# An indirect gather that adds onto edge rows already in SBUF, in place of a VectorE addition, in a four-layer GNN kernel

**Trace summary.** One profiled execution on the slowest core, in us unless ns is written; L12 is line 12 of the kernel. 1 busy time (PEld: TensorE's weight loads), 2 busy tenths in 40 slices (PEclk: granted clock), 3 DMA queues, 4 the chain that ended last, 5 costly groups with the idle time before them and its releaser, 6 DMA issues.

```text
span 4502.6 us, 73107 instructions
## 1 busy us (share of the span) xinstructions
PE 3067.1 (68%) x12255; PEld 2075.0 (46%) x12256; DVE 2921.8 (65%) x8899; ACT 982.5 (22%) x3628; POOL 2834.8 (63%) x2906
## 2 busy tenths in 40 slices
PE   5888866777785577777636666537667765766675
PEld 5777753333335233333524444316555553555553
DVE  5222237777778677777862222268888886888787
ACT  0000002222223222222310000014444442222222
POOL 3777776777771577777017777716666652666664
PEclk7555556666659666666855555568988887888888
DMA  2221114333340333333112112113333322333332
GB/s 68 52 52 52 52 40 112 104 105 104 105 92 0 100 105 104 104 104 104 6 28 52 52 52 53 49 52 88 90 89 91 90 76 72 89 88 89 87 89 75
DMA packets 288760, 339.79 MB, mean 75 GB/s; under 512 B 63778, under 2 KB 226780, under 8 KB 288732
## 3 DMA queue, kind: packets, MB, share of 16 engines
q0 software_dynamic: 107520, 250.80, 20.6%
q1 hardware_dynamic: 181212, 88.70, 6.9%
HBM read 324.53 MB, written 14.71 MB: 75 GB/s over the span
## 4 chain that ended last, share of the span: by engine, by line
POOL 32%; issue 22%; PE 15%; DVE 13%; DMA 11%; ACT 4%; DVEq 2%; POOLq 1%; ACTq 0%; SPq 0%
POOL rings L403 32%; DMA rings<-h_table,idx 7%; PE bank L636 5%; DMA rings<-kv_table,idx 3%; PE bank L735 3%; ACT arena L530 2%; DVE Y L994 1%; PE bank L677 1%; PE bank L651 1%; DVE arena L1153 1%; PE bank L579 1%; DVE arena L903 1%; PE bank L705 1%; DVE rings L1116 1%; PE bank L698 1%
## 5 line engine op out<-in xcount | busy, mean ns | idle before, releaser
L403 POOL DMA_INDIRECT rings<-h_table,idx x1968 | 1865.3, 948 | 903.6 <-issue 802.4
L403 POOL DMA_INDIRECT rings<-kv_table,idx x928 | 930.6, 1003 | 614.6 <-issue 348.2
L636 PE MATMUL bank<-rings 128*128 128x256 f32 x2080 | 1022.6, 613 | 361.5 <-ACT rings L456 202.4
L903 DVE TENSOR_TENSOR arena<-bank,arena 128x256 f32 (+2 forms) x1504 | 577.2, 384 | 986.5 <-PE bank L579 437.3
L579 PE MATMUL bank<-rings 128*128 128x128 f32 x1856 | 722.8, 494 | 319.7 <-DMA rings<-h_table,idx 267.0
L636 PEld LDWEIGHTS bank<-rings 128*128 128x128 f32 x2080 | 469.2, 274 | 913.9 <-DVE arena L903 702.6
L579 PEld LDWEIGHTS bank<-rings 128*128 128x128 f32 x1856 | 468.0, 313 | 517.4 <-DMA rings<-h_table,idx 376.3
L456 ACT ACTIVATE rings<-rings 128x128 f32<-128x128 f32 x1040 | 321.1, 309 | 823.4 <-DVE rings L976 816.1
L976 DVE TENSOR_TENSOR rings<-rings 128x128 f32<-128x128 f32 x1040 | 306.4, 295 | 216.7 <-DMA rings<-h_table,idx 206.3
L705 PE MATMUL bank<-arena,rings 128*128 x1888 | 308.0, 313 | 151.6 <-ACT rings L517 151.6
L735 PE MATMUL bank<-arena,rings 128*128 128x137 f32 (+1 forms) x1856 | 318.6, 339 | 115.5 <-DVE arena L1153 63.4
(11 more groups left out here) (186 smaller groups left out, 2919.0 us busy)
## 6 DMA issues: line engine op xcount, KB each, us to landing
rings<-in_edge_attr SPq DMA_DIRECT2D x1040, 64.0 KB, 1.9
rings<-h_table,idx POOLq DMA_INDIRECT x1968
rings<-kv_table,idx POOLq DMA_INDIRECT x928
kv_table<-arena SPq DMA_DIRECT2D x2, 3200.0 KB, 11.1
h_table<-H SPq DMA_DIRECT2D x3, 1600.0 KB, 7.3
h_table<-arena SPq DMA_DIRECT2D x1, 1600.0 KB, 7.1
out<-X SPq DMA_DIRECT2D x1, 1536.0 KB, 6.9
wrel<-in_L_gnn_weight SPq DMA_DIRECT2D x2, 512.0 KB, 5.5
```

What stands on the lines that cost most here:

```text
L403: nc.gpsimd.indirect_dma_start(out=ring[:, s, :], out_offset=None, in_=table, in_offset=bass.IndirectOffsetOnAxis(ap=idx[:, par, k:k + 1], ...
L636: nc.tensor.matmul(bank[k][:, 0:SEG], ring_xe[:, s, :], ring_oh2[:, s, :], start=True, stop=True)\
L903: v.tensor_tensor(a, bank[(per * par + k) % 8][:, 0:width], a, ALU.add).then_inc(ev(ph + ".added"), 1)
```

**Old kernel.**

| what | value |
|---|---|
| median of three runs | 4516.75 us |
| the profiled execution's time | 4502.63 us |
| its span in the profile | 4502.6 us |
| TensorE busy | 3067.1 us (68%) |
| VectorE busy | 2921.8 us (65%) |
| GpSimd busy | 2834.8 us (63%) |
| ScalarE busy | 982.5 us (22%) |
| chain that ended last | POOL 32%, issue 22%, PE 15%, DVE 13%, DMA 11%, ACT 4% |

**Task.**

```python
def _rgcn_edge_conv(h, xe, src, dst, etype, w, rt, b):
    m = jax.nn.relu(h[src] + xe)
    n = h.shape[0]
    seg = etype * n + dst
    sums = jax.ops.segment_sum(m, seg, num_segments=R * n)
    cnt = jax.ops.segment_sum(jnp.ones((m.shape[0],), m.dtype), seg, num_segments=R * n)
    mean = sums / jnp.maximum(cnt, 1.0)[:, None]
    hr = mean.reshape(R, n, -1)
    out = jnp.einsum('rnd,rdo->no', hr, w)
    return out + h @ rt + b

for l in range(2):
    h = _rgcn_edge_conv(h, xe, src, dst, edge_type, weight[l], root[l], bias[l])
    h = _batch_norm(h, bn_gamma[l], bn_beta[l])
    ...
```

**Patch.** In the two relational layers the gather writes to `ring_xe` with `compute_op=ALU.add`, so that it adds the table's rows onto the edge rows that lie there. Before the eight gathers of a half GpSimd therefore also waits for the half's eight edge loads. VectorE's addition is gone, and ScalarE's ReLU waits for the gather itself. `ring_g` is no longer used in these layers. The edge loads are as before.

```diff
--- before.py
+++ after.py
@@ -190,7 +190,7 @@
                 return 16 * (hv > 0) + hv * H8
             if event == "added":
                 return hv if stage in ATTS else 8 * (hv > 0) + hv * (H8 if stage in RELS else H4)
-            if event in ("msg_sum", "msg_made"):
+            if event == "msg_made":
                 return hv * H8 * (stage in RELS)
             if event == "logits":
                 return 2 * hv * (stage in ATTS)
@@ -397,12 +397,18 @@
                         pool.wait_ge(ev(ph + ".rhs_made"), at(ph + ".rhs_made", h - 1))
                     else:
                         pool.wait_ge(ev(ph + ".step_done"), at(ph + ".step_done", H8 * h + H8))
+                    if ph in RELS:
+                        for k in range(H8):
+                            pool.wait_ge(xe_in[par * H8 + k], edge_rows_seen(ph, i + 1, par))
                     pool.sem_inc(ev("pool_turns"), 1)
                     for k in range(H8):
                         s = par * H8 + k
-                        nc.gpsimd.indirect_dma_start(
-                            out=ring[:, s, :], out_offset=None, in_=table,
-                            in_offset=bass.IndirectOffsetOnAxis(ap=idx[:, par, k:k + 1], axis=0)).then_inc(gath[s], 16)
+                        onto = bass.IndirectOffsetOnAxis(ap=idx[:, par, k:k + 1], axis=0)
+                        if ph in RELS:
+                            nc.gpsimd.indirect_dma_start(out=ring_xe[:, s, :], out_offset=None, in_=table, in_offset=onto,
+                                                         compute_op=ALU.add).then_inc(gath[s], 16)
+                        else:
+                            nc.gpsimd.indirect_dma_start(out=ring[:, s, :], out_offset=None, in_=table, in_offset=onto).then_inc(gath[s], 16)
                 halves(pool, halves_of[ph], half)
 
 
@@ -449,19 +455,19 @@
             for l, ph in enumerate(("rel0", "rel1")):
                 prep = gather_indices(ph, srcB)
 
-                def relus(h, par):
+                def relus(h, i, par):
                     for k in range(H8):
                         s = par * H8 + k
-                        act.wait_ge(ev(ph + ".msg_sum"), at(ph + ".msg_sum", H8 * h + k + 1))
+                        act.wait_ge(gath[s], gathers_seen(ph, i + 1, par))
                         act.activation(ring_xe[:, s, :], ring_xe[:, s, :], ACT.Relu).then_inc(ev(ph + ".msg_made"), 1)
 
                 prep(0, 0, 0)
                 with act.Fori(0, HALVES_B // 2) as i:
                     prep(2 * i + 1, i, 1)
-                    relus(2 * i, 0)
+                    relus(2 * i, i, 0)
                     prep(2 * i + 2, i + 1, 0)
-                    relus(2 * i + 1, 1)
-                relus(HALVES_B - 1, 0)
+                    relus(2 * i + 1, i, 1)
+                relus(HALVES_B - 1, HALVES_B // 2, 0)
                 act.wait_ge(ev(ph + ".added"), at(ph + ".added", 8 + SB))
 
                 def node_block(n, i, par):
@@ -971,9 +977,6 @@
                     dve.wait_ge(ev(ph + ".step_done"), at(ph + ".step_done", step + 1))
                     v.tensor_scalar(ring_oh2[:, s, :], iota_key[:, :, :].rearrange("p r n -> p (r n)"), locB[:, bass.ds(step, 1)], None, ALU.is_equal)\
                         .then_inc(ev(ph + ".hot_made"), 1)
-                    dve.wait_ge(gath[s], gathers_seen(ph, i + 1, par))
-                    dve.wait_ge(xe_in[s], edge_rows_seen(ph, i + 1, par))
-                    v.tensor_tensor(ring_xe[:, s, :], ring_g[:, s, :], ring_xe[:, s, :], ALU.add).then_inc(ev(ph + ".msg_sum"), 1)
                 woven(ph, acc1, blkB, NBB, SEG, H8, produce)
                 for j in range(3):
                     dve.wait_ge(ev(f"{ph}.row{j}"), at(f"{ph}.row{j}", 16))
```

**Effect.** The edit cost 13.5% of the run time.

The changed kernel takes 5122.35 us (5117.06 to 5135.84), against 4514.22 us for the kernel before in the same comparison: a ratio of 1.1354, 95% interval 1.1326 to 1.1382. The forecast, 4665 us with a range to 4930 us, had the direction right and the size wrong by a factor of four: +608 us and not +150 us.

The account below looks back on a forecast made before the run. The prediction took GpSimd's gather stream to set the pace in the relational layers, with a two-half ring loop almost without slack. It summed 4517 + 98 (edge load) + 52 (later landing) to about 4665 us, range 4550 to 4930 us.

Parts of the forecast that it names:

- 98 us for the edge load: Relational layers' ring loop: waiting for the last slot's edge load adds 1.5 us to each of 65 loops, about 98 us.
- 52 us for a later landing: Relational layers' ring loop: an adding gather lands about 0.8 us later, over 65 loops 52 us.
- GpSimd's gather stream sets the pace: Relational layers: gathers of 0.944 us, each followed by about 0.3 us of issue time, set the pace; VectorE waits for them.
- VectorE's addition, 306.4 us busy: Relational layers: 1040 additions, 306.4 us in all, lie behind each gather, outside GpSimd's stream; removing them shortens only a latency.
- The loop over two halves of the ring: Relational layers: the 20 us loop from addition through index copy to GpSimd's later half already closes with almost no slack.
- Gathers land some 8 us behind their issue: Relational layers: the gathers' long landing, some 8 us after issue, may be a backlog that drains while GpSimd waits.
- The rival in which a backlog drains: Relational layers: loop absorbs the edge load, lighter VectorE ends steps sooner, about 4480 us; chance of over 0.5% faster 0.08.
- If an adding gather costs GpSimd more than 1.25 us a piece: Side case, relational layers: if GpSimd or DMA engines need over 1.25 us per adding gather, each 0.2 us over costs 208 us.
- The gather's own time on GpSimd, left at 0.944 us in the sum: Relational layers: the sum took a gather as 0.944 us on GpSimd, with no term for the adding form's extra time.

**Why the direction was right and the size wrong.**

The main cause: GpSimd's own instruction for an indirect gather takes 1.540 us (median) when it adds, where the plain one takes 0.944 us. These gathers were already issued back to back at a pitch of 1.25 us through both relational layers, with an 0.30 us gap behind each and never a longer one. The pitch is now 1.84 us, and 1040 x 0.596 = 620 us; the two layers' gather streams grew by 310.8 + 312.1 = 622.9 us, and the kernel by 608 us. With the addition in the gather alone, into the gather's own buffer, with VectorE's addition kept and no wait for edge loads, the kernel took 5123.59 us. With everything of the change but the adding (plain gathers over the edge rows, after the edge wait, no VectorE addition), it took 4519.68 us, 11 us over the kernel before. Two runs thus put the whole loss on the adding.

That the time rose as forecast was luck in part: the two terms that were summed, 98 us for the edge load and 52 us for a later landing, came to nothing, and the rise came from a cost that the sum had left out.

TensorE's clock is not the cause, though it fell. At 700 to 1340 us its granted share was 0.65 before and 0.50, the lower level of 1.2 GHz, in the changed kernel, and the mean matmul of the relational layers went from 613 to 712 ns. But no half of gathers after a layer's first waited for that work: the gap ahead of it stayed at 0.30 us.

Point by point:

- **GpSimd's gather stream sets the pace: right.** The kernel slowed by what its instructions grew, and the gaps between them stayed at 0.30 us.
- **VectorE's addition, 306.4 us busy, lies behind the stream and its removal saves almost nothing: right.** VectorE was waiting for gathers to land. With plain gathers and the addition left out, nothing was gained (4519.68 against 4508.3 us).
- **The loop over two halves of the ring (16 slots, filled eight at a time) closes with almost no slack, so the wait for the last edge load adds 1.5 us to each of 65 loops, 98 us: wrong.** This step gave the sum its main term. It took a 0.30 us gap labelled with the index copy as a wait that had just ended. The trace of the kernel before, counted from the layer's first gather at 690.36, shows where halves begin:

```profile
1001.12 0.94 POOL L403 DMA_INDIRECT rings<-h_table,idx  x1 [0.30 <-issue]
1002.37 0.94 POOL L403 DMA_INDIRECT rings<-h_table,idx  x1 [0.30 <-issue]
...
1012.48 0.94 POOL L403 DMA_INDIRECT rings<-h_table,idx  x1 [0.30 <-issue]
```

  The gather at 1001.12 is the last of its half. VectorE added its rows at 1003.67, and the index copy that followed their product ended at 1005.98. The half that needs that copy begins at 1012.48, over 6 us later. The gather at 1006.11, on which the label stood, was the fourth of the half in between, and no wait stands before it. An edge load that lands 2 us after its slot is free fits into 6 us. In the changed kernel and in the one with plain gathers over the edge rows, no half after a layer's first waited for it; only the first half of each layer did, about 3 us in the first layer. The term of 98 us measured nothing.
- **Gathers land some 8 us behind their issue, perhaps as a backlog: wrong, by the same miscount.** The gather issued at 1001.12 was used at 1003.67, 2.55 us later; plain gathers of this kind land 2.6 to 2.7 us after issue, adding ones 3.3 us. The rival in which a backlog drains and the time falls to 4480 us had nothing to drain.
- **An adding gather lands about 0.8 us later, 65 loops, 52 us: the 0.8 us, for which no row was given, was near, and its price was nil.** It lands 0.6 us later. The instruction that issues it ends 0.6 us later too, and from that end to the landing both kinds take 1.7 to 1.8 us. A landing was not what the stream waited for.
- **If an adding gather costs GpSimd more than 1.25 us a piece, each 0.2 us over that costs 208 us: the right rule, kept as a side case.** The 1.25 us is the pitch of plain gathers, gap included, so the new pitch of 1.84 us has to be set against it: 0.59 us over, which gives 614 us. Set against the instruction's own 1.54 us the same line would give only 302 us.
- **The gather's own time on GpSimd, left at 0.944 us in the sum: wrong, and this is the step that made the forecast miss.** No row of the kernel before showed the adding form, yet its extra time was put at nothing. It measured 0.596 us a gather, 620 us over 1040 gathers, and the range ended at 4930 us, where 5122.35 us was measured.

What the instruction's duration stands for is told by the Trainium skill, Perfetto Trace Analysis, section DMA Instruction — SWDGE (GPSIMD): the profiler's end of such an instruction is when the last of GpSimd's processors has generated its descriptors (the orders that the DMA engines then carry out), not when data has moved. The traces agree that the end is not the landing: the adding gather's instruction is over after 1.54 us and its data lands 3.3 us after its issue.

The DMA engines' share changed too, but nothing shows it to be the limit. For 1000 to 1200 us, the view of DMA queues (packets, MB, share of 16 engines), of the kernel before and then of the changed one:

```profile
q0 software_dynamic: 5088, 10.43, 19.8%
```

```profile
q0 software_dynamic: 15552, 7.08, 29.5%
```

At 65,536 bytes a gather these are 159 and 108 gathers, so 32 packets each before and 144 after, and 0.25 us and 0.55 us of all 16 engines for one gather (share x 200 us / gathers). Even with the edge loads, 13.0% more in that stretch, the engines are less than half used.

**What to carry to other kernels.**

When an engine issues gathers back to back, the cost of a changed gather is its extra time on that engine times the count, and the work it saves elsewhere is worth only what that other engine was delaying. Price a new form of instruction before anything else: one kernel that mixes a few forms in existing slots gives all their durations in one trace, here to within some 0.1 us, as neighbours shift each other a little (a plain gather took 991 ns behind an adding one and 944 ns behind its like). And before reading a short gap with a releaser's name as a wait without slack, compare it with the gaps around it and count from the stage's first instruction where the wait really stands.

**What the runs showed of the hardware.**

- An adding indirect gather of 128 rows of 512 bytes takes GpSimd 1.540 us, a plain one 0.944 us. With half the row width it still takes 1543 ns. In a kernel that mixes the forms the extra over a plain gather is 488 ns at 64 rows and 576 ns at 128 rows, so most of it is there whatever the rows.
- It also goes out in smaller pieces: 144 packets a gather in place of 32, and 0.55 us in place of 0.25 us of the 16 DMA engines' time.
- A plain gather of 64 rows costs GpSimd nearly what 128 rows cost: 929 against 991 ns side by side. The Trainium skill, DMA: Bandwidth & Descriptors, section Anatomy of one DMA — SWDGE (gpsimd) path, lists descriptor generation as small and variable beside the completion. Here a plain gather's instruction is 0.94 us of some 2.7 us to landing and an adding one's 1.54 us of 3.3 us, and in a stream of 1040 gathers it sets the pitch, together with the gap of 0.30 us; the measurement decides.
